# Last feed-forward stage: the sums of a tile's squares are issued on PE ahead of the work that follows the attention of the batch in front

## The chip, the cores and the metric

The kernel runs on one core of one Trainium2 chip, as one program. The metric is the device time of one execution in microseconds. Several executions are timed, and the median is given; one more execution is profiled.

## What the program computes

Eight stages run one after another over the same 8 batches of 512 tokens with 128 channels: four attentions and four feed-forwards, each followed by a residual addition and a layer norm. The change touches the eighth stage only, `_L3_ffn_ref`, a two-layer transformer block with local attention. Cut to what matters, with 8 heads of 64 channels and windows of 64 tokens:

```python
def _layer(x, wqkv, qs, ksc, wo, lg, lb, w1, b1, w2, b2):
    h = shift_token(x)
    q, k, v = jnp.split(h @ wqkv, 3, axis=-1)
    q, k, v = (to_heads(q), to_heads(k), to_heads(v))
    q = l2norm(q) * qs
    k = l2norm(k) * ksc
    q, k = rotary_xpos(q, k)
    o = local_attention(q, k, v)
    x = x + o @ wo
    h = shift_token(x)
    mu = h.mean(-1, keepdims=True)
    var = h.var(-1, keepdims=True)
    h = (h - mu) / jnp.sqrt(var + 1e-05) * lg + lb
    a, g = jnp.split(h @ w1 + b1, 2, axis=-1)
    h = a * jax.nn.gelu(g, approximate=False)
    x = x + h @ w2 + b2
    return x
for l in range(DEPTH):          # 2 layers
    x = _layer(x, ...)
```

`l2norm` needs, for each token and head, the sum of the squares of the head's 64 channels. These sums are what the change moves.

## The kernel before, in words

The stage is the function `local_ffn`. Channels lie on the 128 partitions and tokens along the free axis. A unit is one batch of one layer, so there are 16 units (2 layers x 8 batches). The program of each engine is written out by hand and runs in order; engines wait for one another only through counting semaphores, which the small class `Signals` counts per unit.

The attention of a unit is cut into 8 halves: 4 tiles of 128 tokens, each with 4 heads at a time. Its queries and keys are 8 tiles of 128 channels by 512 tokens. All engines run the same two loops: over `period` (-2 to 17) and, inside, over the step `n` (0 to 7). In one step several units are under way at once:

- **The query and key tiles**, one per step, for a unit one or two periods ahead (`tiles_from`). PE projects the tile (`project`, L2492) into one of two PSUM banks, for which it waits until the tile two before it has been normalised. DVE multiplies it by the sines and the cosines (L2734 `cross`, L2743 `keep_straight`), ACT squares it (L2648 `square`, after both), PE sums the squares of each head with a matrix of ones (L2497 `norm_sums`, which waits for the square), ACT turns the sums into a factor with a logarithm and an exponential in the next step (L2638 and L2640), SP's transfers swap rows and POOL adds (L2463 `rotate`), and two steps after the projection DVE multiplies by the factor (L2753 `normalise`).
- **The attention of the unit of this period**, one half per step: scores on PE (L2510 the mask, L2518, for the half after this one), the maximum on DVE (L2763), exponentials on ACT (L2659), the reciprocal on DVE (L2772), the scaling on POOL (L2455), turning on PE (L2530), a copy on DVE (L2780), the products with the values on PE (L2549), a copy of the result `f_o` on DVE (L2788). In even steps PE also projects values (L2558 `make_v`), which ACT copies (L2671).
- **What follows the attention of the batch in front** (the unit before, or the one before that). `AFTER` says how many steps behind: `AFTER = {"attn": 2, "mean": 4, "var": 5, "gate0": 7, ..., "value0": 8, ..., "ffn": 11}`. By step of a period this is: step 0 values 0 and 1 (L2583), step 1 value 2, step 2 the attention's output (L2564, eight passes), step 3 the feed-forward's output (L2590, six passes), step 4 the mean (L2569), step 5 the variance (L2574, of the squared mid tile that ACT makes at L2676), step 6 nothing, step 7 gates 0 to 2 (L2579), which ACT passes through a gelu (L2690) with a table load before and one after. Each of these takes one of two PSUM banks in turn (`rest`), and waits until the bank's last reader is done.

The order of one step on PE is: turn, project, scores, products, in even steps the value projection, the following work, and at the end the sums of the tile projected in this very step (for the first unit, whose tiles use four banks, the sums come earlier, one step behind). In each step ACT does: exponentials, logarithm and exponential of the sums of the step before, the square, then what the following work asks of it, then the copy of values. DVE does in each step: normalise, copy of the turned tile, sines and cosines, what the following work asks of it, reciprocal, maximum, copy of `f_o`. The copy of `f_o` for a unit's first half waits until PE has done the attention's output of the unit before it, which reads the same tile.

A matmul of 128 x 512 in f32 shows in the trace as two passes, each with its load of weights.

Of the kernel before, what the change touches and what calls it, by code (L numbers as in the profile page):

```python
# [2244 lines left out]
def local_ffn(nc, tag, X, Y, PS, C, W):  # L2245
# [16 lines left out]
    with ExitStack() as ctx:  # L2262
# [75 lines left out]
        def w(u, name):  # L2338
            return W[f"{name}{layer(u)}"]

        def is_unit(u):
            return 0 <= u < UNITS
# [6 lines left out]
        def half_at(period, n, ahead):  # L2349

            at = period * HALVES + n + ahead
            return divmod(at, HALVES) if 0 <= at < UNITS * HALVES else None
# [5 lines left out]
        def qk_bank(u, m):  # L2358

            return (4, 5, 2, 3)[m % 4] if u == 0 else 4 + m % 2  # L2360
# [5 lines left out]
        def due(period, n, d):  # L2366

            u = period - 1 - d // HALVES
            return u if d % HALVES == n and is_unit(u) else None
# [13 lines left out]
        def tiles_from(period, n, back):  # L2383


            at, m = divmod((period + 1) * HALVES + n - back + 2, TILES)
            return [(at, m)] if is_unit(at) else []
# [86 lines left out]
        def _(pe):  # L2474
# [3 lines left out]
            def rest(use, release, u, n):  # L2478

                bank = bank_of[u, use]  # L2480
                if held[bank]:
                    pe.wait_ge(held[bank][0].sem, held[bank][0].at(held[bank][1], held[bank][2]))
                held[bank] = (release, u, n)
                return PS[:, bank, :]

            def project(u, m):
                if m == 0:
                    pe.wait_ge(h_ready[u % 3].sem, h_ready[u % 3].at(u // 3, 32))
                before = tile_before(u, m, 4 if u == 0 else 2)
                if before:  # L2490
                    pe.wait_ge(qk_ready.sem, qk_ready.at(before[0], before[1] + 1))
                pe.matmul(PS[:, qk_bank(u, m), :], w(u, "qk")[:, bass.ts(ORDER[m], P)], h[:, u % 3, :],  # L2492
                          start=True, stop=True).then_inc(projected.sem, 1)

            def norm_sums(u, m):
                pe.wait_ge(sq_ready.sem, sq_ready.at(u, m + 1))
                pe.matmul(PS[:, qk_bank(u, m), :], W["head_ones"], sq[:, m % 2, :], start=True, stop=True)\  # L2497
                  .then_inc(summed.sem, 1)

            def scores(u, n):  # L2500
                tt, side = n // 2, n % 2
                if n < 2:
                    pe.wait_ge(qk_ready.sem, qk_ready.at(u, 4 * (n + 1)))
                before = half_before(u, n, 1)
                if before:
                    pe.wait_ge(exped.sem, exped.at(before[0], before[1] + 1))
                for odd in range(2):
                    for blk in range(2):
                        rows = slice(64 * blk, 64 * blk + 64)
                        pe.matmul(PS[rows, odd, 256 * side:256 * side + 256], C["ident_bf"][:, rows],  # L2510
                                  W["mask_first" if tt == 0 else "mask"], start=True, stop=False)
                for i in range(2):
                    pair = 2 * side + i
                    for blk in range(2):
                        for odd in range(2):
                            rows = slice(64 * odd, 64 * odd + 64)
                            first = tt * P + 64 * blk
                            mm = pe.matmul(PS[64 * blk:64 * blk + 64, odd, 256 * side + P * i:256 * side + P * i + P],  # L2518
                                           q[rows, u % 2, pair, first:first + 64],
                                           k[rows, u % 2, pair, first:first + P], start=False, stop=(i == 1))  # L2520
                mm.then_inc(scored.sem, 1)

            def turn(u, n):
                g = u * HALVES + n
                pe.wait_ge(normed.sem, normed.at(u, n + 1))
                before = half_before(u, n, 1)
                if before:
                    pe.wait_ge(turned_kept.sem, turned_kept.at(before[0], before[1] + 1))
                for i in range(4):
                    mm = pe.transpose(PS[:, 2, bass.ts(i, P)], probs[:, g % 2, i, :], C["ident"])  # L2530
                mm.then_inc(turned.sem, 1)

            def products(u, n):
                tt, side = n // 2, n % 2
                g, gv = u * HALVES + n, u * TT + tt
                pe.wait_ge(turned_kept.sem, turned_kept.at(u, n + 1))
                before = half_before(u, n, 1)
                if before:
                    pe.wait_ge(o_kept.sem, o_kept.at(before[0], before[1] + 1))
                if side == 0:  # L2540
                    pe.wait_ge(v_ready.sem, v_ready.at(u, tt + 1))
                    pe.wait_ge(v_even_ready[gv % 2].sem, v_even_ready[gv % 2].at(gv // 2, 32))
                for i in range(2):
                    for blk in range(2):
                        for odd in range(2):
                            hd = 2 * (2 * side + i) + odd
                            at = v_even[:, gv % 2, bass.ts(hd, 64)] if blk == 0 else v[:, gv % 3, bass.ts(hd, 64)]
                            first = 256 * side + P * i + 64 * blk
                            mm = pe.matmul(PS[64 * odd:64 * odd + 64, 3, first:first + 64], at,  # L2549
                                           probs_t[:, g % 2, 2 * odd + i, 64 * blk:64 * blk + 64],  # L2550
                                           start=True, stop=True)
                mm.then_inc(pv_done.sem, 1)

            def make_v(u, tt):
                if tt == 0:
                    pe.wait_ge(h_ready[u % 3].sem, h_ready[u % 3].at(u // 3, 32))
                bank = rest(f"v{tt}", v_ready, u, tt + 1)
                pe.matmul(bank, h[:, u % 3, bass.ts(tt, P)], w(u, "v"), start=True, stop=True).then_inc(v_made.sem, 1)  # L2558
# [48 lines left out]
            for period in PERIODS:  # L2607
                for n in range(HALVES):
                    if half_at(period, n, -1):
                        turn(*half_at(period, n, -1))  # L2610
                    for u, m in tiles_from(period, n, 0):
                        project(u, m)
                    for u, m in tiles_from(period, n, 1):
                        if u == 0:
                            norm_sums(u, m)
                    if half_at(period, n, 1):
                        scores(*half_at(period, n, 1))
                    if half_at(period, n, -2):
                        products(*half_at(period, n, -2))
                    if is_unit(period) and n % 2 == 0:  # L2620
                        make_v(period, n // 2)
                    for use, d in AFTER.items():
                        u = due(period, n, d)
                        if u is not None:
                            follow[use](u)
                    for u, m in tiles_from(period, n, 0):
                        if u > 0:
                            norm_sums(u, m)

        @block.scalar  # L2630
        def _(act):
# [569 lines left out]
```

## Time and profile before

| | |
|---|---|
| median of 3 runs | 4424.21 us |
| lowest and highest | 4422.41 and 4425.1 us |
| the profiled execution | 4420.82 us, its span 4418.9 us |
| mean granted clock of TensorE | 0.956 |
| PE, DVE, ACT, POOL busy over the span | 87%, 70%, 62%, 36% |
| the stage `local_ffn` | from about 3500 us to 4393 us of the span |

The span runs from the first to the last instruction of the profiled execution; its time is a little longer. Shares over the span mix eight stages with different limits, so the stage at hand is read by itself, in stretches. All times in rows are us from the start of the span. PE is TensorE's matmuls, PEld its loads of weights. In brackets stands how long the engine had stood idle before, and what it then waited for.

### The profile page before, as it was taken

How to read it: one execution, taken by the hardware profiler on the slowest of the kernel's cores; microseconds unless marked ns; L12 is line 12 of the kernel's file. 1: busy time of each engine (PE TensorE's matmuls, PEld its weight loads, DVE VectorE, ACT ScalarE, POOL GpSimd, SP SyncE). 2: the span in 40 equal slices, each digit the busy share in tenths (PEclk: the TensorE clock that was granted, in tenths of full speed). 3: DMA queues.
4: the chain of work that ended last, by engine and by line, in shares of the span. 5: the costliest groups of instructions: out<-in, count | busy, mean ns of one | idle time of the engine just before them, and what ended most of it. 6: DMA issues, size and time to landing. Idle time of an engine off the chain costs nothing. (4 is left out here: it accounts for less than half of the span.)

```text
span 4418.9 us, 70062 instructions
## 1 busy us (share of the span) xinstructions
PE 3828.6 (87%) x24474; PEld 1532.1 (35%) x24474; DVE 3100.5 (70%) x4838; ACT 2747.3 (62%) x4407; POOL 1609.4 (36%) x1140
## 2 busy tenths in 40 slices
PE   5677777776999999997999988888888789999987
PEld 0122222223434444443444432222222244444443
DVE  5899999996566664554555558888889366666664
ACT  7999999996335554225322236777778566666664
POOL 7999999995222220000200001122210143333331
PEclk9999999998899999999999998999999799999999
DMA  1222333334132313331333221111110232222221
GB/s 69 39 35 49 61 60 61 58 41 80 59 81 45 54 27 91 99 99 45 125 102 104 98 73 25 25 25 26 36 33 5 66 78 70 69 70 70 71 69 39
DMA packets 225119, 268.86 MB, mean 61 GB/s; under 512 B 94952, under 2 KB 134248, under 8 KB 223984
## 3 DMA queue, kind: packets, MB, share of 16 engines
q1 hardware_dynamic: 224752, 264.11, 24.8%
q8 instruction: 213, 3.49, 0.3%
q14 instruction: 154, 1.26, 0.1%
HBM read 164.63 MB, written 36.45 MB: 46 GB/s over the span
## 5 line engine op out<-in xcount | busy, mean ns | idle before, releaser
L1776 POOL TENSOR_TENSOR a_dmg<-a_d_pad 128x1856 f32<-128x1856 f32 (+3 forms) x256 | 1002.5, 3972 | 36.3 <-PE PS L1883 21.1
L1456 ACT ACTIVATE a_probs<-PS 128x512 f32<-128x512 f32 x1024 | 539.7, 604 | 225.0 <-PE PS L1294 223.8
L2085 DVE SCALAR_TENSOR_TENSOR a_bond<-a_a_pad,a_pos,PS 128x512 f32<-128x512 f32 (+3 forms) x1024 | 665.2, 714 | 0.3 <-PE PS L1883 0.3
L1505 DVE TENSOR_REDUCE a_mx<-PS 128x2 f32<-128x1024 f32 x512 | 601.7, 1218 | 54.3 <-PE PS L1281 44.7
L592 ACT ACTIVATE m_silu<-PS 128x512 f32<-128x512 f32 x344 | 205.4, 597 | 625.9 <-PE PS L521 624.7
L1965 ACT ACTIVATE a_dmg<-a_dmg,w_a 128x1856 f32<-128x1856 f32 (+3 forms) x256 | 489.7, 1913 | 4.0 <-POOL a_dmg L1776 4.0
L1957 ACT ACTIVATE a_bond<-a_bond 128x1856 f32<-128x1856 f32 (+3 forms) x256 | 466.8, 1823 | 25.9 <-DVE a_bond L2085 24.8
L686 DVE TENSOR_TENSOR m_prod<-m_silu,PS 128x512 f32<-128x512 f32 x344 | 236.3, 687 | 298.4 <-PE PS L525 289.4
L1883 PE MATMUL PS<-a_dmg,w_a 128*32 128x480 f32 (+3 forms) x2048 | 279.9, 620 | 132.6 <-ACT a_dmg L1965 131.8
L1883 PE MATMUL PS<-a_bond,w_a 128*32 128x480 f32 (+3 forms) x2048 | 284.9, 630 | 122.1 <-ACT a_bond L1957 109.3
L521 PE MATMUL PS<-X,w_m 128*128 128x512 f32 x688 | 358.3, 603 | 0.0
L525 PE MATMUL PS<-X,w_m 128*128 128x512 f32 x688 | 355.8, 599 | 0.5 <-DVE m_prod L686 0.5
L533 PE MATMUL PS<-m_hid,w_m 128*128 128x512 f32 x688 | 351.6, 594 | 0.0
L1305 PE MATMUL PS<-a_probs,a_v_aug 128*32 128x512 f32 x2048 | 285.3, 630 | 11.6 <-ACT a_o_raw L1427 11.6
L693 DVE TENSOR_TENSOR m_hid<-m_prod,m_spread 128x512 f32<-128x512 f32 x336 | 235.8, 702 | 66.5 <-DMA m_spread<-scratch 21.4
L1007 ACT ACTIVATE a_probs<-PS 128x512 f32<-128x512 f32 (+1 forms) x384 | 183.9, 524 | 156.8 <-PE PS L886 156.3
L2463 POOL TENSOR_TENSOR f_straight<-f_straight,f_swap 128x512 f32<-128x512 f32 x128 | 162.3, 1268 | 288.2 <-DMA f_swap<-f_crossed 283.4
L1281 PE MATMUL PS<-a_k_str,a_q_str 32*128 32x512 bf16 x1024 | 197.6, 394 | 73.8 <-ACT a_inv L1432 15.0
L1050 DVE TENSOR_REDUCE a_mx<-PS 128x2 f32<-128x1024 f32 (+3 forms) x256 | 204.7, 821 | 74.5 <-PE PS L866 63.9
L1294 PE MATMUL PS<-a_q_max,a_k_str 32*128 32x512 bf16 x1024 | 235.7, 394 | 21.6 <-ACT a_probs L1456 10.1
L1236 POOL TENSOR_TENSOR a_neg_max<-a_mx,a_nil 128x16 bf16<-128x16 f32 x64 | 16.7, 261 | 609.2 <-DVE a_mx L1505 609.2
L2455 POOL TENSOR_TENSOR f_probs<-f_probs,f_inv_tot 128x512 f32<-128x512 f32 x128 | 133.0, 1039 | 281.0 <-DVE f_inv_tot L2772 280.9
(310 smaller groups left out, 6305.4 us busy)
## 6 DMA issues: line engine op xcount, KB each, us to landing
f_swap<-f_crossed SPq DMA_DIRECT2D x512, 64.0 KB, 2.0
m_spread<-scratch SPq DMA_DIRECT2D x152, 192.0 KB, 2.8
m_spread<-scratch SPq DMA_DIRECT2D x208, 128.0 KB, 2.9
scratch<-a_probs SPq DMA_DIRECT2D x64, 256.0 KB, 10.8
f_v_even<-f_v SPq DMA_DIRECT2D x128, 128.0 KB, 2.3
strip_scratch<-a_parts SPq DMA_DIRECT2D x96, 128.0 KB, 2.3
m_spread<-scratch SPq DMA_DIRECT2D x48, 256.0 KB, 3.8
m_spread<-scratch SPq DMA_DIRECT2D x144, 64.0 KB, 2.7
```

What stands on the lines that cost most here:

```text
L521: pe.matmul(PS[:, (b * NT + f) % 2, :], W["gate"][:, bass.ts(f, P)], X[:, b, :], start=True, stop=True).then_inc(gate_ready.sem, 1)
L525: pe.matmul(PS[:, 2 + (b * NT + f) % 2, :], W["up"][:, bass.ts(f, P)], X[:, b, :], start=True, stop=True).then_inc(up_ready.sem, 1)
L533: pe.matmul(PS[:, 6 + b % 2, :], W["down"][:, bass.ts(f, P)], hid[:, g % 3, :], start=(f == 0), stop=(f == NT - 1)).then_inc(hid_used.sem, 1)
L686: dve.tensor_tensor(prod[:, g % 2, :], silu[:, g % 3, :], PS[:, 2 + (b * NT + f) % 2, :], ALU.mult)\
L1305: mm = pe.matmul(PS[32 * j:32 * j + 32, 7, :], v_aug[:, st, 4 * j + g // 2, :], probs[:, step % RING, j, :], start=(st == 0), stop=(st == ...
L1456: act.activation(probs[:, step % RING, j, :], PS[:, 4 + v % 3, :], ACT.Exp)\
L1505: dve.tensor_reduce(mx[:, g % 2, tt, 2 * pr:2 * pr + 2], PS[:, bank:bank + 2, :], AX, ALU.max, negate=True).then_inc(maxed.sem, 1)
L1776: return pool.tensor_tensor(dmg[:, n % RING, :, t0:], later, own, ALU.subtract)
L1883: mm = pe.matmul(PS[32 * c:32 * c + 32, bank, t0:], W[wname][:, 32 * k:32 * k + 32], data[:, n % RING, c, t0:], start=(k == 0), stop=(k == 3))
L1957: act.activation(bond[:, n % RING, :, t0:], bond[:, n % RING, :, t0:], GATE)\
L1965: act.activation(dmg[:, n % RING, :, t0:], dmg[:, n % RING, :, t0:], GATE, bias=W["b_dmg"])\
L2085: m = dve.scalar_tensor_tensor(bond[:, n % RING, c, t0:], a_pad[:, g, d + t0:d + T], pos[:, d:d + 1], PS[:, OWN + g, t0:], ALU.add, ALU.su ...
```

## The change

In the loop of PE's program, the loop that issues the sums for the units after the first is moved from the end of a step to the place ahead of the following work. The same instructions are issued with the same waits; only their order on PE is another.

```diff
@@ -2619,13 +2619,13 @@
                         products(*half_at(period, n, -2))
                     if is_unit(period) and n % 2 == 0:
                         make_v(period, n // 2)
+                    for u, m in tiles_from(period, n, 0):
+                        if u > 0:
+                            norm_sums(u, m)
                     for use, d in AFTER.items():
                         u = due(period, n, d)
                         if u is not None:
                             follow[use](u)
-                    for u, m in tiles_from(period, n, 0):
-                        if u > 0:
-                            norm_sums(u, m)
 
         @block.scalar
         def _(act):
```

## Rows read from the trace of the kernel before

**Rows 1.** Busy time by stretch, one period: PE, PEld, DVE, ACT, POOL, granted clock, DMA.

```profile
3903.25:3956.73 53.48, 48.60 (x391) 24.49 (x390) 34.35 (x63) 33.78 (x100) 18.41 (x16) 1.00 0.29 70
```

**Rows 2.** Waits of PE in one period: us in total, times, longest.

```profile
PE PS L2510 <- ACT f_probs L2659: 1.5, 1, 1.5
PE PS L2574 <- ACT f_sq_mid L2676: 1.2, 1, 1.2
...
PE PS L2579 <- ACT f_gelu L2690: 0.8, 1, 0.8
```

**Rows 3.** Timeline of step 2 (start us, us, engine, line, operation), with the attention's output.

```profile
3911.73 0.60 ACT L2648 ACTIVATE f_sq<-PS 128x512 f32<-128x512 f32 x1 [0.95 <-DVE f_straight L2743]
...
3912.69 3.60 PE L2564 MATMUL PS<-f_o,w_f 128*128 128x512 f32 x8
...
3916.12 1.02 PE L2497 MATMUL PS<-f_sq,w_f 128*128 128x512 f32 x2
...
3916.39 0.42 DVE L2788 COPY f_o<-PS 128x256 f32<-128x256 f32 x1 [3.38 <-PE PS L2564]
...
3916.73 0.68 DVE L2753 SCALAR_TENSOR_TENSOR f_k<-PS,f_straight 128x512 f32<-128x512 f32 x1
...
3917.47 0.30 PEld L2492 LDWEIGHTS PS<-f_h,w_f 128*128 128x128 f32 x2
```

**Rows 4.** Timeline of step 3, in period 1 and in a later period.

```profile
3599.49 1.13 PE L2497 MATMUL PS<-f_sq,w_f 128*128 128x512 f32 x2 [0.58 <-ACT f_sq L2648]
...
3920.08 0.60 ACT L2648 ACTIVATE f_sq<-PS 128x512 f32<-128x512 f32 x1 [1.70 <-DVE f_straight L2743]
...
3920.08 2.84 PE L2590 MATMUL PS<-f_gated,w_f 128*128 128x512 f32 x6
```

**Rows 5.** Timeline of step 5, with the variance, to the next step's first work on PE.

```profile
3932.18 0.60 ACT L2648 ACTIVATE f_sq<-PS 128x512 f32<-128x512 f32 x1 [1.36 <-DVE f_straight L2743]
...
3932.77 0.63 ACT L2676 ACTIVATE f_sq_mid<-f_centre 128x512 f32<-128x512 f32 x1
...
3933.45 0.30 PEld L2574 LDWEIGHTS PS<-f_sq_mid,w_const 128*128 128x128 f32 x2 [1.34 <-ACT f_sq_mid L2676]
...
3935.27 0.60 PE L2530 MATMUL PS<-w_const,f_probs 128*128 128x128 f32 x4
```

**Rows 6.** Timeline of step 7, with the gates.

```profile
3944.02 0.60 ACT L2648 ACTIVATE f_sq<-PS 128x512 f32<-128x512 f32 x1 [1.05 <-DVE f_straight L2743]
3944.02 1.98 PE L2579 MATMUL PS<-f_hn,w_f 128*128 128x512 f32 x4
...
3945.93 1.26 ACT L2690 ACTIVATE f_gelu<-PS,f_bias 128x512 f32<-128x512 f32 x2
...
3946.73 0.30 PEld L2579 LDWEIGHTS PS<-f_hn,w_f 128*128 128x128 f32 x2 [1.56 <-issue]
...
3947.90 0.69 ACT L2690 ACTIVATE f_gelu<-PS,f_bias 128x512 f32<-128x512 f32 x1 [0.70 <-PE PS L2579]
```

**Rows 7.** Timeline of steps 0 and 1, with the values, to the turn of step 2.

```profile
3901.43 0.30 PEld L2583 LDWEIGHTS PS<-f_hn,w_f 128*128 128x128 f32 x2 [0.66 <-ACT f_v L2671]
...
3906.19 0.60 ACT L2648 ACTIVATE f_sq<-PS 128x512 f32<-128x512 f32 x1 [1.55 <-DVE f_straight L2743]
...
3906.87 0.30 PEld L2583 LDWEIGHTS PS<-f_hn,w_f 128*128 128x128 f32 x2 [0.75 <-DVE f_gated L2819]
...
3908.73 0.42 PEld L2530 LDWEIGHTS PS<-w_const,f_probs 128*128 128x128 f32 x4 [0.70 <-POOL f_probs L2455]
```

**Rows 8.** Busy time by stretch, columns as in rows 1, near the end of the stage.

```profile
4321.55:4324.80 3.25, 0.00 (x1) 0.03 (x1) 0.80 (x2) 3.08 (x10) 0.00 (x0) 1.00 0.00 0
...
4326.40:4330.50 4.10, 4.10 (x8) 1.80 (x7) 0.54 (x2) 1.98 (x9) 0.00 (x0) 0.60 0.07 17
```

**Rows 9.** Waits of ACT over the whole stage: us in total, times, longest.

```profile
ACT f_sq L2648 <- DVE f_straight L2743: 152.9, 110, 8.1
ACT PS L2638 <- PE PS L2497: 76.7, 63, 5.8
```

## The prediction

> **What bounds the kernel now.** The page comes first: the change touches only the last feed-forward stage, so nothing before it can move and only its pattern matters. Second, busy time by stretch. One period of eight steps lasts 53.48 us, of which PE is busy 48.60 us at granted clock 1.00, while DVE, ACT and POOL reach 34.35, 33.78 and 18.41 us [rows 1]. PE in its program order is the bound, and a change of order pays only where PE now stands still. Third, the waits of PE in one such period [rows 2]: 1.5 us for the exponentials in step 0, 1.2 us for the squared mid tile in step 5, 0.8 us for a gelu in step 7. Fourth, the timeline at each kind of following work [rows 3 to 7], read for one thing: has ACT finished this step's squares when PE would now ask for them?
>
> An even step puts a value projection (0.86 us of PE) between the products and the new place of the sums. An odd step puts nothing there, and its square starts about when the products end.
>
> The moved work is one pair of passes per tile. A pass is (3916.12 - 3912.69) / 8 = 0.43 us [rows 3], so a pair is 0.86 us of PE wherever it stands. Nothing is added or removed, no DMA is moved, and no SP or POOL queue is passed. What changes is who is behind whom on PE: the following work now stands behind the sums' wait for the square and behind their 0.86 us, and the sums no longer stand behind it. The order differs in 94 steps: with tiles still running, attention output, mean and variance in 14 periods each, feed-forward output, gates, and the values of steps 0 and 1 in 13 each.
>
> **Attention output (step 2, 14 times).** The square runs 3911.73 to 3912.33, beside the value projection, so the sums start at once. The output's eight passes end 0.86 us later. DVE waits for them: its copy of o stood 3.38 us for that and started 0.27 us after the last pass, then normalises the next tile (3916.73 to 3917.41), and PE's projection starts at 3917.47, right behind [rows 3]. So copy, normalising and projection move by 0.86 us, and PE, done sooner with its turn, idles. Cost 0.86 each, 12.0 us; the cover is nil, since the projection already starts 0.06 us after what releases it. Bounds 0.75 to 0.95.
>
> **Feed-forward output (step 3, 13 times).** Now it starts at 3920.08; the square ends at 3920.68 [rows 4]. With 0.05 us from ACT's end to PE (mid square to variance, [rows 5]) the sums start at 3920.73: a stall of 0.65 us. The trace has the very case: in period 1 no feed-forward output stands in this step, and the sums idled PE 0.58 us for the same square [rows 4]. I take 0.65 because output would have started at 3920.08; bounds 0.55 to 0.72. Its reader, DVE's addition, comes a step later and does not wait. Sum 8.5 us.
>
> **Mean (step 4, 14 times).** Value projection, sums, mean: the same 2.6 us of PE in another order, the square hidden beside the first. The mean is read a step later. 0, bounds 0 to 0.1.
>
> **Variance (step 5, 14 times).** PE now waits for the squared mid tile, made after the square on ACT: square 3932.18 to 3932.78, mid square to 3933.40, variance from 3933.45, next step at 3935.27 [rows 5]. With the sums first, they start at 3932.83; two pairs take 3935.27 - 3933.45 = 1.82 us as now; the mid square is ready before the second. The step ends 0.62 us earlier, just the length of the mid square. Gain 8.7 us; bounds 0.45 to 0.75.
>
> **Gates (step 7, 13 times).** Now gates 0 and 1 start at 3944.02 and are long done when ACT, after a table load, starts the gelus at 3945.93; gate 2 waits for gelu 0 to free its bank and starts at 3946.73, and gelu 2 runs at 3947.90 [rows 6]. The square ends at 3944.62, so the sums start at 3944.67; two pairs (1.82) bring gate 0 through at 3946.49, and 0.21 us later ACT can read it, as gelu 2 shows (1.17 from start to reader, 0.96 of it the pair). Gelu 0 starts at 3946.70, 0.77 us late, gate 2 and gelu 2 follow, and behind gelu 2 stand the table load back and the exponentials of step 0, for which PE already waits 1.5 us [rows 2]. What PE saves by having its sums done is eaten there. Cost 0.77 each, 10.0 us; bounds 0.4 to 0.85.
>
> **Values (steps 0 and 1, 13 times each).** In step 0 value 1 waits for ACT's copy that frees a bank (load unit idle 0.66 us, PE about 0.1); the sums fill that: gain 0.1, 1.3 us, bounds 0 to 0.2. In step 1 value 2 waits for a gated tile until 3906.87; the square ends at 3906.79, so the sums use the wait, but the next turn waits for POOL until 3908.73 [rows 7]: 0, bounds -0.1 to 0.1.
>
> **The sum.** 12.0 + 8.5 - 8.7 + 10.0 - 1.3 = +20.5 us, against the profiled execution's own 4420.82 us (its span 4418.9 and 1.9 around it): 4441.3. The median shown is 3.4 us above that execution, so I predict 4444.7 for a median. All bounds at the low end give 10.5 + 7.2 - 10.5 + 5.2 - 2.6 - 1.3 = +8.5, all at the high end 13.3 + 9.4 + 1.4 - 6.3 + 11.0 + 1.3 = +30.1.
>
> **One rule against the trace.** After 3.25 us in which PE did nothing at the end of the stage, the granted clock averaged 0.60 over the next 4.10 us, that is, mostly the lower of the two levels, 1.2 instead of 2.4 GHz [rows 8]. In the period the clock stays at 1.00 over the 1.5 us wait [rows 1, 2]; after the change that wait is 1.5 + 0.77 + 0.1 = 2.4 us, between the two. The Trainium skill, "TensorE: Matmul & The Clock Gate", section on HAM oscillation, says that idle gaps put the array back to half rate; the trace agrees for the 3.25 us gap, and nothing in these rows shows it for 2.4 us. By the rule at its hardest the sum would be rival C's, by the period's rows it is the forecast's.
>
> **Rivals.**
> A, faster: what ends each step is the path sums, logarithm, normalising, not PE's order. ACT waits 76.7 us for sums, 63 times [rows 9]; if all of it reached the steps' ends and the three costs of 30.5 us stayed, the time is 4424.2 - 76.7 + 30.5 = 4378. It turns faster once more than 30.5 of the 76.7 us come through. Against: right after, ACT waits again, 152.9 us in 110 waits for DVE's straight tile before the square [rows 9], so an earlier logarithm only lengthens that wait. 4%.
> B, no change: step 2 finds cover (DVE's copy is not what ends there), so its 12.0 us vanish: +8.5, 4432.7. Against: the projection's start 0.06 us behind the normalising [rows 3]. 9%.
> C, much slower: the clock falls after each longer wait in step 0. One fall costs 4.10 x (1 - 0.60) = 1.6 us [rows 8], 13 of them 21: 4466; a few of them 4450 to 4458. 11%.
>
> **Numbers.** Forecast 76%, A 4%, B 9%, C 11%. This kernel's measurement can tell about 0.2%, 8.8 us, from no change. The forecast lies above that but for its lowest corner, 1%: faster 0.04, same 0.10, slower 0.86. The range runs from B's side of the forecast, 4431, to a C with some falls, 4458; outside are A, the worst of C, and a miss in the bounds, some 15 to 20% together.
>
> **What would show it.** Right: a period of about 55.0 us instead of 53.48; new PE waits of about 0.6 us for the square in steps 3 and 7; the variance's 1.2 us wait gone, a shorter one for the square before the sums; the projection of step 3 waiting some 0.9 us for a normalised tile; the exponentials' wait at 2.3 us; ACT's wait for sums mostly gone without profit. Wrong: the period at 53.5 us or less, the projection of step 3 not waiting, gelu 0 still starting with the table load's end, or a granted clock under 1.00 inside the periods, which would be C.

## The result, and the profile after

The changed kernel takes 4450.12 us in the median of five runs (4445.87 to 4471.73) against 4423.82 us before (five runs, 4420.38 to 4425.1). The ratio over all runs is 1.0078, interval 1.0054 to 1.0102: slower, by more than the 20.5 us forecast. Two of the five runs, 4445.87 and 4446.39, lie within 2 us of the predicted 4444.7; two, 4465.94 and 4471.73, lie beyond the range. The profiled execution is the run of 4465.94 us, 45.1 us above the profiled one of before, and it shows both parts of that.

Busy time by stretch of the changed kernel, columns as in [rows 1]: two periods, an early and a later one.

```profile
3645.09:3700.13 55.04, 48.79 (x392) 24.58 (x391) 34.21 (x63) 33.51 (x102) 18.45 (x16) 1.00 0.28 68
3814.82:3872.86 58.04, 51.80 (x392) 26.07 (x391) 34.31 (x63) 33.51 (x101) 18.46 (x17) 0.94 0.27 65
```

The early period is 1.56 us longer than the one of before at the same granted clock and the same PE work (48.79 against 48.60 us busy): that is the order. The later one is 3.00 us longer still, and there PE is busy 3 us more at a mean clock of 0.94: that is the clock. Nine periods in a row have this length.

The waits of PE (us in total, times, longest), which answer to [rows 2]: first one more line of the period of before, then the early period of the changed kernel.

```profile
PE PS L2492 <- DVE f_k L2753: 0.8, 1, 0.8
```

```profile
PE PS L2510 <- ACT f_probs L2659: 2.4, 1, 2.4
PE PS L2497 <- ACT f_sq L2648: 2.3, 4, 0.6
PE PS L2492 <- DVE f_k L2753: 1.5, 2, 0.8
```

The wait for the squared mid tile is gone; four waits of 0.6 us for the square stand in the odd steps; the projection waits twice for a normalised tile where it waited once; the wait for the exponentials has grown from 1.5 to 2.4 us.

The timeline of steps 2 and 3, which answer to [rows 3, 4]:

```profile
3699.17 1.02 PE L2497 MATMUL PS<-f_sq,w_f 128*128 128x512 f32 x2
...
3700.03 3.60 PE L2564 MATMUL PS<-f_o,w_f 128*128 128x512 f32 x8
...
3703.73 0.42 DVE L2788 COPY f_o<-PS 128x256 f32<-128x256 f32 x1 [4.24 <-PE PS L2564]
3704.07 0.68 DVE L2753 SCALAR_TENSOR_TENSOR f_k<-PS,f_straight 128x512 f32<-128x512 f32 x1
3704.81 0.30 PEld L2492 LDWEIGHTS PS<-f_h,w_f 128*128 128x128 f32 x2 [0.98 <-DVE f_k L2753]
3704.81 1.13 PE L2492 MATMUL PS<-f_h,w_f 128*128 128x512 f32 x2 [0.75 <-DVE f_k L2753]
3707.42 0.60 ACT L2648 ACTIVATE f_sq<-PS 128x512 f32<-128x512 f32 x1 [4.95 <-DVE f_straight L2743]
3708.07 0.30 PEld L2497 LDWEIGHTS PS<-f_sq,w_f 128*128 128x128 f32 x2 [0.72 <-ACT f_sq L2648]
...
3709.03 2.74 PE L2590 MATMUL PS<-f_gated,w_f 128*128 128x512 f32 x6
```

In step 2 the sums come first, DVE's copy of o now stands 4.24 us for the output instead of 3.38, and the next projection waits for the normalising behind it. In step 3 PE waits for the square before the output can be issued.

Steps 5 and 7, which answer to [rows 5, 6]:

```profile
3720.82 1.13 PE L2497 MATMUL PS<-f_sq,w_f 128*128 128x512 f32 x2 [0.58 <-ACT f_sq L2648]
...
3722.64 0.60 PE L2530 MATMUL PS<-w_const,f_probs 128*128 128x128 f32 x4
...
3732.01 1.28 ACT L2690 ACT_TABLE_LOAD   x1
3732.04 0.30 PEld L2497 LDWEIGHTS PS<-f_sq,w_f 128*128 128x128 f32 x2 [0.72 <-ACT f_sq L2648]
...
3734.07 0.69 ACT L2690 ACTIVATE f_gelu<-PS,f_bias 128x512 f32<-128x512 f32 x1 [0.78 <-PE PS L2579]
...
3739.68 0.41 PE L2510 MATMUL PS<-wb_f,wb_const 128*64 128x256 bf16 x4 [2.39 <-ACT f_probs L2659]
```

The sums and the variance take the 1.82 us to the next step's turn without a further wait. In step 7 gelu 0 no longer starts with the table load's end but 0.78 us later, when gate 0 is there.

The fall of the clock, in a later step 0: the stretch up to the scores, and from the scores to the next step.

```profile
3793.00:3796.41 3.41, 1.02 (x4) 0.22 (x3) 2.21 (x4) 3.38 (x11) 0.00 (x0) 0.95 0.08 19
3796.41:3804.52 8.11, 8.11 (x45) 4.21 (x45) 1.78 (x4) 4.49 (x14) 2.30 (x2) 0.60 0.25 60
```

PE does one projection, then waits 2.39 us, and the granted clock falls to its lower level (1.2 of 2.4 GHz) for most of the work up to the next step; the mean over it is 0.60.

The length of a wait does not decide alone. At the end of the stage the changed kernel has the same wait of 3.25 us as the kernel before in [rows 8]; there the clock fell in the work that followed, here it stays at 1.00 over the wait and the next 5.70 us of work:

```profile
4367.72:4370.97 3.25, 0.00 (x1) 0.03 (x2) 0.81 (x2) 3.07 (x10) 0.00 (x0) 1.00 0.00 0
4370.97:4376.67 5.70, 5.70 (x66) 3.15 (x66) 1.83 (x5) 1.99 (x9) 1.04 (x1) 1.00 0.20 46
```

ACT's waits over the stage, which answer to [rows 9]:

```profile
ACT f_sq L2648 <- DVE f_straight L2743: 238.0, 110, 8.1
...
ACT PS L2638 <- PE PS L2497: 15.5, 9, 5.8
```

The wait for the sums fell by 61 us and the wait for the straight tile behind it rose by 85 (by 77 in the filled kernel below, where the clock holds in the periods): the earlier sums only lengthened the next wait.

### The profile page after: what moved, and what is told of

The parts are those of the page before. It is cut to its first block and busy times, and to the rows that moved or that the text cites. A ratio compares the mean times of both kernels' runs of the same rounds, so it can differ in the third digit from the quotient of the medians.

```text
span 4464.0 us, 70062 instructions
## 1 busy us (share of the span) xinstructions
PE 3852.8 (86%) x24474; PEld 1549.8 (35%) x24474; DVE 3098.1 (69%) x4838; ACT 2744.0 (61%) x4407; POOL 1609.5 (36%) x1140
```

## The experiments

Two theories stood at the start. The first: the order costs 1.55 us a period, as summed up in the prediction, and the rest is the clock falling behind the longer wait in step 0. The rival: all of it is order, or the spread comes from somewhere else. These runs were taken in three sets, on three chips, and there the kernel before itself spreads more (4414 to 4435 us, 4412 to 4433 and 4416 to 4438), so the length of a period, read from the profile, tells more than the totals. A ratio compares with the kernel before of the same set. Periods are counted from one attention's output to the next, thirteen up to the fourteenth output.

**The change once more.**

> The changed kernel once more. Theory (order plus clock): the order costs 1.55 us a period, about +21 us in all, and each period whose longer wait in step 0 is followed by a fall of the granted clock costs 3.0 us more; how many periods fall differs from run to run. So the fastest runs lie near 4445, the others anywhere up to 4475, always in step with a lower mean clock. Rival (everything is order): all runs agree within 0.3% at one time near 4450.

Measured: six runs from 4439.81 to 4471.64, median 4451.68, ratio 1.0068 (1.0045 to 1.0091). Two periods of it, by stretch:

```profile
3819.08:3874.12 55.04, 48.80 (x391) 24.57 (x390) 34.22 (x63) 33.51 (x101) 18.47 (x17) 1.00 0.28 68
3874.12:3930.81 56.69, 50.44 (x392) 25.23 (x391) 34.22 (x63) 33.51 (x101) 18.46 (x17) 0.97 0.27 66
```

Here the clock fell in only four periods, the second, sixth, tenth and thirteenth; the first three of them are 1.6 to 1.7 us longer and not 3.0, the thirteenth is 56.97 us. The others from the third to the twelfth are 55.04 or 55.05 us. So the order's cost is the same in both profiles, and the clock's differs, in how often and how long it falls. The mean clock of a run goes with its time: 0.958 in the run of 4439.81, 0.948 in that of 4471.64.

**The changed kernel with the wait filled.**

```diff
+                    if n == 0 and half_at(period, n, -1) and half_at(period, n, 1):
+                        pe.wait_ge(turned_kept.sem, turned_kept.at(period - 1, HALVES))
+                        for i in range(2):
+                            pe.matmul(PS[:, 2, :], C["ident"], W["cos"][:, 0:T], start=True, stop=True)
                     if half_at(period, n, 1):
                         scores(*half_at(period, n, 1))
```

> The changed kernel with two idle-time matmuls of 0.86 us each added in step 0, between the projection and the scores, into the bank of the turned tile after DVE's copy of it; their result is not used. Theory: the gap that lets the clock fall is gone, the order's cost stays: period 55.0 us in every period, clock 1.00 inside the periods, all runs at 4444 to 4447 with no spread. Rival (the spread has nothing to do with this gap): the same spread as the changed kernel, up to 4475, or slower still by the added 1.7 us a period, 24 us.

Measured: 4439.82 (4431.73 to 4442.52), ratio 1.0027 (1.0016 to 1.0038). A period, and its wait for the exponentials:

```profile
3813.74:3868.79 55.05, 50.71 (x395) 25.25 (x394) 34.22 (x63) 33.55 (x101) 18.50 (x17) 1.00 0.28 68
```

```profile
PE PS L2510 <- ACT f_probs L2663: 0.5, 1, 0.5
```

From the second period to the thirteenth each is 55.03 to 55.05 us but one of 55.37, none with a lower clock, though PE does 1.9 us more. The order's cost stays and the clock's is gone. The total lies 13.6 us above its kernel before (7 to 17 by the interval), not 20.5, while the profiled execution, one of the slowest of the eight, gives 22 us more than the profile of before from the stage's first projection to the end. This is not resolved. The added work may also keep off single falls such as kernels with the shorter wait show (below), but in the old order (below) the filled kernel is at most 0.13%, 6 us, faster than the one before, by its interval. The totals of this chip spread by 21 us without any change, so "no spread" was too much to expect.

**The longer wait alone.** Here no following work is delayed; the sums of step 7 stand between gates 1 and 2, where PE waited anyway.

```diff
+                    sums = [(u, m) for u, m in tiles_from(period, n, 0) if u > 0]
                     for use, d in AFTER.items():
                         u = due(period, n, d)
                         if u is not None:
+                            if use == "gate2":
+                                for at in sums:
+                                    norm_sums(*at)
+                                sums = []
                             follow[use](u)
+                    for at in sums:
+                        norm_sums(*at)
```

> The kernel before with the sums of step 7 alone moved, to between gates 1 and 2, where PE waits anyway. No following work is delayed: gelu 2, the exponentials and the scores keep their times, but PE is done 0.86 us sooner and so idles about 2.5 us instead of 1.5 before the scores of step 0. Theory: nothing from the order (53.5 us a period, 4424 where the clock holds), and falls of the clock in some periods of some runs, about 1.5 to 3 us each, so 4424 to 4460 with a spread. Rival (falls need the changed order elsewhere): 4424 flat.

Measured: 4447.81 (4441.2 to 4452.37), ratio 1.0053 (1.0041 to 1.0065). Two periods, and the wait:

```profile
3758.71:3812.20 53.49, 48.51 (x392) 24.50 (x391) 34.32 (x64) 33.77 (x100) 18.45 (x17) 1.00 0.29 70
3812.20:3867.25 55.05, 50.07 (x391) 25.30 (x390) 34.41 (x64) 33.77 (x100) 18.46 (x17) 0.97 0.28 68
```

```profile
PE PS L2510 <- ACT f_probs L2663: 2.4, 1, 2.4
```

The scores are no later than before, as the period of 53.49 us shows; only PE is done sooner and stands empty for longer. Nine of the thirteen periods have a lower clock; seven of them are 1.4 to 1.6 us longer than 53.49, the second is 55.34 us and the thirteenth 57.40. A wait that costs nothing by itself makes the kernel half a per cent slower.

**The same with the wait filled**, by the two pairs of the diff above.

> The kernel with the sums of step 7 between gates 1 and 2, as in the run of the gap alone, with two added pairs of matmuls of 0.86 us in step 0 ahead of the scores, their result not used. Theory (the empty stretch before the scores lets the clock fall): no fall in any period, every period 53.5 us as in the kernel before, time that of the kernel before within 0.2%. Rival (it is the place of the sums in step 7 that costs): periods of 54.9 to 55.0 us come back, and +0.5%.

Measured: 4424.18 against 4424.53, ratio 0.9996 (0.9987 to 1.0005). No period has a lower clock; most are 53.49 or 53.50 us:

```profile
3809.62:3863.11 53.49, 50.42 (x395) 25.21 (x394) 34.31 (x64) 33.78 (x100) 18.45 (x17) 1.00 0.29 70
```

With the two before, this closes the square: with the new order or without, some periods lose to the clock where the wait is 2.4 us, and none does where it is filled. The rival (the place of the sums in step 7) falls. A few periods are 0.2 to 1.0 us longer at full clock, in two of them with a wait of the turn for POOL; the kernel before has two such periods too (54.24 and 53.98 us).

**All but the gates.** In this and the next four the sums are early only in the steps named:

```diff
+                    early = n in (0, 1, 2, 3, 4, 5, 6)
                     for u, m in tiles_from(period, n, 0):
-                        if u > 0:
+                        if u > 0 and early:
                             norm_sums(u, m)
...
+                    for u, m in tiles_from(period, n, 0):
+                        if u > 0 and not early:
+                            norm_sums(u, m)
```

> The change in all steps but step 7, where the sums stay behind the gates. Theory: attention output +12.0, feed-forward output +8.5, variance -8.7, values -1.3: +10.5, so 4434.5; the wait for the exponentials stays at 1.5 us, so the clock holds and the runs agree within 0.1%. Rival (the spread comes from the 0.6 us stalls in the other steps): the spread stays.

Measured: 4436.3 against 4426.24, ratio 1.0023 (1.0013 to 1.0032), so +10.1. A period:

```profile
3815.97:3870.25 54.28, 48.72 (x392) 24.57 (x390) 34.19 (x63) 33.40 (x101) 18.46 (x17) 1.00 0.29 69
```

It is 0.79 us longer than 53.49, the sum of the terms left (0.86 + 0.65 - 0.62 - 0.10). One period of thirteen did fall, so the shorter wait of 1.5 us is not safe either; "the clock holds" was not quite so. The runs spread (4428.25 to 4446.73) as those of before do.

**One part alone**: the attention's output, `early = n in (2,)`; the feed-forward's output, `(3,)`; the gates, `(7,)`; variance and values, `(0, 5)`.

> Only step 2 changed: sums ahead of the attention's output. By the prediction's term 14 x 0.86 = +12.0 us, 4436; the projection of step 3 waits 0.75 to 0.9 us for a normalised tile. Rival (cover in step 2): +0 to +2.

> Only step 3 changed: sums ahead of the feed-forward's output. By the term 13 x 0.65 = +8.5 us, 4432.5, with a PE wait of 0.58 us for the square. Rival (absorbed by a wait further on): 0.

> Only step 7 changed: sums ahead of the gates. By the term 13 x 0.77 = +10.0 us where the clock holds, 4434; with falls of the clock after the wait of 2.4 us, up to 13 x 3.0 more and a spread between runs. Rival (no delay through gelu 0): 4424.

> Only steps 0 and 5 changed: sums ahead of the values 0 and 1 and ahead of the variance. By the terms -8.7 - 1.3 = -10.0 us: 4414, faster than the kernel before, no falls and no spread. Rival (the earlier end of step 5 is given back by a later wait): 4424.

One period of each at full clock, in this order; for the gates also two in which the clock fell:

```profile
3810.33:3864.68 54.35, 48.73 (x392) 24.49 (x391) 34.17 (x63) 33.69 (x101) 18.46 (x17) 1.00 0.29 70
```

```profile
3809.24:3863.38 54.14, 48.68 (x391) 24.49 (x390) 34.27 (x64) 33.72 (x100) 18.49 (x17) 1.00 0.29 69
```

```profile
3759.82:3814.06 54.24, 48.67 (x391) 24.49 (x390) 34.30 (x64) 33.89 (x100) 18.45 (x17) 1.00 0.29 69
3814.06:3871.23 57.17, 51.60 (x391) 26.05 (x390) 34.40 (x64) 33.88 (x100) 18.46 (x17) 0.94 0.27 65
3871.23:3927.04 55.81, 50.24 (x391) 25.39 (x390) 34.40 (x64) 33.89 (x100) 18.47 (x17) 0.97 0.28 67
```

```profile
3750.02:3802.79 52.77, 48.51 (x392) 24.57 (x390) 34.27 (x64) 33.59 (x100) 18.47 (x17) 1.00 0.29 71
```

| part | predicted, us a period | measured, period - 53.49 | time against before, ratio |
|---|---|---|---|
| attention's output | +0.86 | +0.86 | 4439.26 / 4419.84, 1.0042 (1.0027 to 1.0056) |
| feed-forward's output | +0.65 | +0.65 | 4429.41, 1.0021 (1.0008 to 1.0034) |
| gates, clock holding | +0.77 | +0.75 to 0.77 | 4448.66, 1.0053 (1.0033 to 1.0074) |
| variance and values | -0.72 | -0.72 | 4410.18, 0.9976 (0.9965 to 0.9987) |
| sum | +1.56 | +1.55 | all: 55.04 - 53.49 = +1.55 |

The parts add up to the whole, which leaves nothing for the mean and for step 1, as the prediction had it. The waits are where they were expected: the attention's run waits twice for a normalised tile, 1.5 us in all, where the kernel before waits once, and the feed-forward's run waits 0.6 us for the square. In the feed-forward's run and in that of variance and values one period each fell, to 55.75 and 54.46 us, though the wait for the exponentials is 1.5 us there; so "no falls" was not quite right, nor was "no spread" (4402.62 to 4422.77).

The gates' run shows the whole trouble in one step: periods of 54.24 to 54.26 us where the clock holds, 55.81 and 57.17 where it falls. The attention's total, +18.6 us by its ratio, lies above the 12 us that its periods say; 12 is the low end of its interval, and the rest isn't explained by its profile, taken in the fastest of its seven runs.

**Variance and values, with the wait filled** by one pair.

> Sums early in steps 0 and 5 alone, with one added pair of 0.86 us in step 0 ahead of the scores, in the 1.5 us in which PE waits there. Theory: periods of 52.77 us, none longer by a fall (the run without the pair had one of 54.46), so 0.24% to 0.3% faster than the kernel before. Rival (the added pair delays the scores): periods of 53.0 or more.

```profile
3805.18:3857.95 52.77, 49.56 (x393) 24.86 (x392) 34.29 (x64) 33.63 (x100) 18.50 (x17) 1.00 0.29 71
```

Measured: 4414.62 against 4424.53, ratio 0.9975 (0.9964 to 0.9985). No period has a lower clock. The ratio is that of the kernel without the added pair, 0.9976: both beat the kernel before and the changed one, and keeping off a rare single fall is worth less than these runs can tell. Four periods were 53.0 to 53.9 us at full clock, as the rival said, three of them with a wait of the turn for POOL of 0.2 to 0.9 us. Whether the pair has a part in that is not shown: the run without it has a period of 53.51 us too.

## Why the prediction was right or wrong

**The order, step by step, was right.** The terms came out within 0.02 us a period (table above; variance and values were measured only together, the zeros only through the sum), with the waits where the text put them: the projection behind the normalising, the 0.58 us for the square that period 1 had shown in [rows 4], gelu 0 0.78 us late, the variance's wait gone. Multiplying by 13 or 14 was a little too much: between the first and the fourteenth output the order made 18.5 us in the first profile and 19.2 in that of the filled kernel, since the periods at the ends differ (in the first profile the first grew by 0.90 us, the second by 0.79, the thirteenth by 1.33). Two runs, 4445.87 and 4446.39, lie close to the forecast of 4444.7, but they were not profiled, and their mean clock, 0.955, is also that of the run of 4450.12. That they are order without falls is not shown; the filled kernel's total of +13.6 us leaves room for a few falls in them, and then their closeness would be luck.

**What failed is the step on the clock.** The text saw that the wait in step 0 would grow to 2.4 us, between the 1.5 us after which the clock had held and the 3.25 us after which it had fallen [rows 8], and took the holding case as the likely one, with 11% for rival C. In truth some periods fell in every profile taken of a kernel with the 2.4 us wait, four to ten of thirteen. The price was mis-sized too: 1.6 us was right for a single fall (1.65 in the second profile), but falls of double the cost, 2.9 to 3.0 us, were not foreseen, and they came in nine periods in a row. In the profiled execution the stretch from the first to the fourteenth attention's output grew by 47.2 us; nine falls of 3.0 and one of 1.7 make 28.7 of it, and the order the other 18.5; the tail of the stage, where before had a fall of its own [rows 8], gave 2.2 us back. The text also took the 4.10 us at a mean of 0.60 in [rows 8] for the time right behind the wait; PE worked 1.6 us between the two at a mean of 0.95, and the clock fell only towards their end. The price came out the same.

The rule weighed there is borne out, in part: in the run of the wait alone 53.49 us periods turn into 55.05 at a mean clock of 0.97, after waits of 2.4 us. The Trainium skill, "TensorE: Matmul & The Clock Gate", section "HAM oscillation", has idle gaps putting the array back to half rate again and again in one kernel; the run agrees on that, but the gaps that the section describes are longer than the one here, and on this the run decides.

**The range** ended at 4458 because only "a few" falls were let into it. It holds the median, 4450.12; the ratio over all five runs times 4424.2 is 4458.7, just outside.

**The rivals.** A fell as argued: ACT's wait for the sums turned into a wait for the straight tile. B fell: step 2 has no cover. C holds, together with the forecast, not in place of it.

**Left open**: what decides which periods fall. Within one execution the falls follow a regular pattern. In the gates' run lengths of about 57.2, 55.8 and 54.3 us follow one another four times (the last of them 54.74); in the run of the longer wait alone, from the fourth period to the twelfth, three that fell follow each one at full clock; in the second profile of the changed kernel every fourth fell up to the tenth, in the first one nine in a row at 3.0 us. So the falls are not scattered at random within a run, but two executions of one kernel can follow different patterns, and no run here shows what sets the pattern. It is also open why the kernel before spreads more on one chip than on another. Part of the spread arises ahead of the stage: the stage's first projection starts between 3499.5 and 3507.4 us in the twelve profiles, though nothing ahead of it was changed. And the runs of the kernel before, too, go with their mean clock: 0.959 in one of 4411.82 us, 0.951 in one of 4432.99.

## What to carry to other kernels

On an engine that issues in order, moving work ahead pays only where the engine now waits and where the moved work's own input is ready: here that was one step of eight, and moving the sums in that step (and in step 0) alone is 0.24% faster than before, while moving them everywhere is slower. Work on one engine is covered only until its reader's next instruction is on the path: a delay of 0.86 us in the attention's output went through DVE's copy and normalising to the next projection undiminished. When a change lets PE finish sooner ahead of a wait that stays, count the longer empty stretch as a risk of a lower clock and not as slack; here independent matmuls in that stretch, where nothing else needed PE, kept the clock up.

## What the runs showed of the hardware that was not expected

A wait of PE of 2.4 us was enough for the granted clock to fall to its lower level, in four to ten of thirteen periods of a profile; after waits of 1.5 us it fell in none or one of thirteen. The falls followed a regular pattern within an execution, another in each profile, and one wait of 3.25 us passed without a fall. One fall cost 1.4 to 1.7 us or 2.9 to 3.0 us, and how many came differed between two profiles of one kernel, ten and four; its runs took 4440 to 4472 us. Two pairs of matmuls whose result nobody reads, 1.7 us of PE in that wait, took the falls in the periods away and made the kernel faster: 1.0027 instead of 1.0068 in the new order, 0.9996 instead of 1.0053 in the old one.
